# A timetable of its own for the first two batches, a fill through a 32-bit view, and the turn of the maxima behind the value product

### What does this kernel compute?

```python
# x (8, 512, 256), cond (8, 128)
# 1. a conditioned adapter: the weights are scaled and shifted for each batch
w_down = down_project * (cond @ down_gamma) + cond @ down_beta
w_up = up_project * (cond @ up_gamma) + cond @ up_beta
h = relu(x @ w_down) @ w_up + x
# 2. layer norm and causal attention, 16 heads of 16
q, k, v = split(layernorm(h) @ w_qkv.T)
x = x + softmax(causal(q @ k.T / 4)) @ v
# 3. a conditioned linear layer, then 8 experts (2 for each row) and a shared one
x = x + ffn(cond2(x))
```

### What does the change do?

The projections, stack loads and loads of rows get a table of their own for batches 0 and 1. V0 and V1 of batch 0 now stand behind the first scores, as do UP1, the norm and the transposes of batch 1. Rows of later batches are loaded at earlier steps, and the rest of x is loaded after DN of batch 0. The ones in `ks` are filled as 32-bit words of two bf16 ones, ahead of the fills of `vh`, which move to step -18; PE waits for the mask and the ones only at their first use. `shift_turn` is issued after `weigh_group`, not before it.

```diff
--- before.py
+++ after.py
@@ -30,7 +30,15 @@
 PROJECT = {"MD": -13, "MU": -12, "DN": -11, "UP0": -10, "UP1": -9, "LN": -4, "XH": -4, "XT0": -3, "XT1": -1,
            "QK0": 1, "QK1": 2, "QK2": 8, "V0": 9, "V1": 10, "QK3": 11}
 
-FIRST_OUT, FIRST_IN, SECOND_OUT, NEXT_ROWS = 3, 8, 12, -26 + 16
+FIRST_PROJECT = (
+    {"MD": -29, "MU": -28, "DN": -27, "UP0": -26, "UP1": -25, "LN": -20, "XH": -20, "XT0": -19, "XT1": -17,
+     "QK0": -15, "QK1": -14, "QK2": -8, "QK3": -5, "V0": 1, "V1": 2},
+    {"MD": -4, "MU": -3, "DN": -2, "UP0": -1, "UP1": 0, "LN": 2, "XH": 2, "XT0": 3, "XT1": 4,
+     "QK0": 5, "QK1": 6, "QK2": 8, "V0": 9, "V1": 10, "QK3": 11})
+
+FIRST_OUT, FIRST_IN, SECOND_OUT, NEXT_ROWS = 3, 8, 12, -24
+
+FIRST_STACKS = ((-13, -12, -4, -3), (7, 8, 12, 16))
 
 S_UNITS = (((3, 0),), ((2, 0), (0, 384)), ((1, 0),))
 
@@ -39,6 +47,9 @@
 T_UNITS = (((0, 0),), ((1, 0), (3, 384)), ((2, 0),))
 
 HEAD_LAG = 8
+
+
+TWO_ONES = float(np.array([0x3F803F80], np.uint32).view(np.float32)[0])
 
 
 def since(eng, semaphore, value):
@@ -145,6 +156,7 @@
     COL = 32
     LAG = HEAD_LAG
     RINGS = 3
+    CLEAR_AT = -18
     STACK = 9 * 16
 
     x1, ident, zeros, condt, wdec = k.x1, k.ident, k.zeros, k.condt, k.wdec
@@ -233,7 +245,11 @@
     at_step = {s: [] for s in STEPS}
     for n in range(B):
         for name, lead in PROJECT.items():
-            at_step[H * (n - 1) + lead].append((n, name))
+            at_step[FIRST_PROJECT[n][name] if n < 2 else H * (n - 1) + lead].append((n, name))
+    for s in STEPS:
+        at_step[s].sort(key=lambda entry: entry[0])
+    stack_steps = {n: FIRST_STACKS[n] if n < 2 else tuple(H * (n - 1) + lead for lead in (
+        FIRST_OUT, FIRST_IN, SECOND_OUT, H)) for n in range(B)}
 
     def shift_of(s):
 
@@ -265,6 +281,7 @@
 
         @block.sync
         def _(sp):
+            x_rows = x.rearrange("b (t p) d -> p (b t) d", p=P)
             sp.dma_start(condt[:], cond_t).then_inc(cond_in, 16)
             sp.dma_start(modw[:], mod_w).then_inc(modw_in, 16)
             sp.dma_start(downw[:], down.rearrange("(k p) n -> p k n", p=P)).then_inc(consts_in, 16)
@@ -272,10 +289,8 @@
             sp.dma_start(gam[:], gamma).then_inc(consts_in, 16)
             sp.dma_start(bet[:], beta).then_inc(consts_in, 16)
             sp.dma_start(xt, x_t[0].rearrange("(k p) s -> p k s", p=P)).then_inc(xt_in, 16)
-            x_rows = x.rearrange("b (t p) d -> p (b t) d", p=P)
             sp.dma_start(x1[:, 0:NQ], x_rows[:, 0:NQ]).then_inc(x_in, 16)
             sp.dma_start(wqkv[:], wqkv_t.rearrange("(k p) n -> p k n", p=P)).then_inc(wqkv_in, 16)
-            sp.dma_start(x1[:, NQ:], x_rows[:, NQ:]).then_inc(x_rest_in, 16)
 
             def half_out(n, half):
 
@@ -302,23 +317,23 @@
                     row += m * HD
 
             for s in STEPS:
-                n, left = divmod(s - FIRST_OUT + H, H)
-                if left == 0 and 0 <= n < B:
-                    half_out(n, 0)
-                n, left = divmod(s - FIRST_IN + H, H)
-                if left == 0 and 0 <= n < B:
-                    half_in(n, 0)
-                n, left = divmod(s - SECOND_OUT + H, H)
-                if left == 0 and 0 <= n < B:
-                    half_out(n, 1)
-                n, left = divmod(s, H)
-                if left == 0 and 0 <= n < B:
-                    half_in(n, 1)
-                n, left = divmod(s - NEXT_ROWS + H, H)
-                if left == 0 and 0 < n < B:
+                for n, (first_out, first_in, second_out, second_in) in stack_steps.items():
+                    if s == first_out:
+                        half_out(n, 0)
+                    if s == first_in:
+                        half_in(n, 0)
+                    if s == second_out:
+                        half_out(n, 1)
+                    if s == second_in:
+                        half_in(n, 1)
+                for n in range(1, B):
+                    if s != (1 if n == 2 else H * (n - 1) + NEXT_ROWS):
+                        continue
 
                     sp.wait_ge(proj_full, proj(n - 1, "DN") + 1)
                     sp.dma_start(xt, x_t[n].rearrange("(k p) s -> p k s", p=P)).then_inc(xt_in, 16)
+                    if n == 1:
+                        sp.dma_start(x1[:, NQ:], x_rows[:, NQ:]).then_inc(x_rest_in, 16)
                 i, h = divmod(s, H)
                 if i == 0 and h == 1:
                     sp.wait_ge(made, 6)
@@ -427,11 +442,11 @@
         def _(pe):
             pe.wait_ge(modw_in, 16)
             pe.wait_ge(ident_ready, 1)
-            pe.wait_ge(mask_ready, 2)
-            pe.wait_ge(ones_ready, 1)
 
             def scores(g, u):
                 i, h = divmod(g, H)
+                if g == 0 and u == 0:
+                    pe.wait_ge(mask_ready, 2)
                 if h % HALF == 0 and u == 0:
 
                     pe.wait_ge(stack_in[h // HALF], STACK * (i + 1))
@@ -447,6 +462,8 @@
                 last.then_inc(s_full, 1)
 
             def scores_by_key(g, u):
+                if g == 0 and u == 0:
+                    pe.wait_ge(ones_ready, 1)
                 if g % GH == 0 and u == 0:
 
                     q = g // GH
@@ -547,12 +564,12 @@
                         scores_by_key(s - LAG, u)
                 for n, name in at_step[s]:
                     project(n, name)
-                if shift_of(s) is not None:
-                    shift_turn(shift_of(s))
                 if weighed(s - 1) is not None:
                     fold_group(weighed(s - 1))
                 if weighed(s) is not None:
                     weigh_group(weighed(s))
+                if shift_of(s) is not None:
+                    shift_turn(shift_of(s))
 
 
         @block.scalar
@@ -625,12 +642,14 @@
         @block.vector
         def _(dve):
             v = nc.vector
-            for par in range(2):
-                v.memset(vh[par][:], 0.0).then_inc(v_cleared, 1)
-            dve.wait_ge(v_cleared, 2)
-            for par in range(2):
-                v.memset(vh[par][:, :, :, HD:HD + 1], 1.0).then_inc(v_cleared, 1)
-            v.memset(ks[KROWS:KROWS + SHIFT], 1.0).then_inc(ones_ready, 1)
+            def clear():
+                for par in range(2):
+                    v.memset(vh[par][:], 0.0).then_inc(v_cleared, 1)
+                dve.wait_ge(v_cleared, 2)
+                for par in range(2):
+                    v.memset(vh[par][:, :, :, HD:HD + 1], 1.0).then_inc(v_cleared, 1)
+
+            v.memset(ks[KROWS:KROWS + SHIFT].bitcast(F32), TWO_ONES).then_inc(ones_ready, 1)
             dve.wait_ge(x_in, 16)
 
             def maxima(g):
@@ -698,6 +717,8 @@
                                 ).then_inc(norm_ready, 1)
 
             for s in STEPS:
+                if s == CLEAR_AT:
+                    clear()
                 normal = [n for n, name in at_step[s] if name == "LN"]
                 for n in normal:
```

### What did one profiled run look like?

The page is one execution under the profiler, slowest core; times in us unless marked ns, Lnnn a source line. Parts: engine busy times, 40 slices in busy tenths (PEclk is TensorE's granted clock), DMA queues, the critical chain, the costliest instruction groups (busy, mean ns, idle before and its releaser), DMA issues. The chain is left out here.

```text
span 992.9 us, 15049 instructions
## 1 busy us (share of the span) xinstructions
PE 749.6 (75%) x4892; PEld 483.7 (49%) x4892; DVE 554.1 (56%) x1262; ACT 426.3 (43%) x934; POOL 401.6 (40%) x607
## 2 busy tenths in 40 slices
PE   2556679988899888998785877879685199999920
PEld 0223345544555445454453524434575188888820
DVE  5212566667576666676664713634674056666645
ACT  0101145544455444554453542724663066666610
POOL 1211245335453453534431332644777434444420
PEclk9755899999999999999997978959798589999975
DMA  7053716445364552644527006122000113333269
GB/s 241 0 116 76 137 33 132 67 86 114 66 133 66 97 111 56 135 65 97 102 65 204 2 1 182 72 67 79 20 24 25 50 54 97 91 97 92 86 206 334
DMA packets 82356, 93.78 MB, mean 94 GB/s; under 512 B 39087, under 2 KB 71000, under 8 KB 79082
## 3 DMA queue, kind: packets, MB, share of 16 engines
q1 hardware_dynamic: 69482, 76.69, 33.3%
q0 software_dynamic: 5504, 11.54, 3.3%
q10 hardware_dynamic: 7296, 4.59, 1.5%
HBM read 61.73 MB, written 30.67 MB: 93 GB/s over the span
## 5 line engine op out<-in xcount | busy, mean ns | idle before, releaser
L640 DVE TENSOR_REDUCE nmax<-s_b 128x1 f32<-128x512 f32 (+3 forms) x512 | 213.3, 481 | 105.8 <-PE s_b L445 105.8
L568 ACT ACTIVATE probs_t<-t_b 128x512 f32<-128x512 f32 (+1 forms) x384 | 180.1, 526 | 184.2 <-PE t_b L457 183.0
L1362 PE MATMUL ebank<-ew_hi,split 128*128 (+1 forms) x624 | 151.8, 307 | 12.4 <-DVE x L1536 6.4
L441 PE MATMUL s_b<-ks,qs 96*128 96x512 bf16 (+3 forms) x512 | 141.7, 305 | 6.0 <-DVE nmax L640 4.6
L457 PE MATMUL t_b<-qs,ks 99*128 99x512 bf16 (+3 forms) x512 | 132.4, 304 | 9.9 <-DMA qs<-shift_p 9.1
L404 POOL TENSOR_SCALAR_AFFINE_SELECT probs_t<-probs_t 128x384 f32<-128x384 f32 x128 | 67.0, 523 | 178.2 <-ACT probs_t L568 178.2
L1362 PEld LDWEIGHTS ebank<-ew_hi,split 128*128 128x128 f32 (+1 forms) x624 | 108.8, 193 | 29.8 <-issue 19.7
L481 PE MATMUL ot_b<-probs_t,vh 128*32 128x512 f32 (+3 forms) x1024 | 93.4, 504 | 30.3 <-POOL probs_t L407 20.1
L1339 POOL DMA_INDIRECT yr_d<-arena x72 | 69.0, 959 | 98.8 <-DVE arena L1566 96.7
L445 PE MATMUL s_b<-causal,ident_b 128*128 128x128 bf16 x512 | 100.2, 222 | 0.0
L390 POOL TENSOR_TENSOR arena<-arena,zeros 128x512 bf16<-128x512 f32 x32 | 33.2, 1038 | 164.6 <-DVE arena L684 164.6
(11 more groups left out here) (190 smaller groups left out, 1272.0 us busy)
## 6 DMA issues: line engine op xcount, KB each, us to landing
stack_d<-arena SPq DMA_DIRECT2D x16, 768.0 KB, 4.2
qs<-stack_d SPq DMA_DIRECT2D x96, 128.0 KB, 4.6
arena<-yr_d SPq DMA_DIRECT2D x16, 512.0 KB, 10.5
arena<-in_w_dram SPq DMA_DIRECT2D x9, 704.0 KB, 4.5
ks<-stack_d SPq DMA_DIRECT2D x16, 384.0 KB, 7.8
arena<-disp_d SPq DMA_DIRECT2D x36, 128.0 KB, 2.6
arena<-in_x_t_dram SPq DMA_DIRECT2D x8, 512.0 KB, 5.6
ks<-stack_d SPq DMA_DIRECT2D x16, 256.0 KB, 8.5
```

The source lines that it names most:

```text
L441: nc.tensor.matmul(s_b[u][:, at:at + (qt + 1) * P], qs[0:KROWS, ring(g), g % HALF, qt * P:(qt + 1) * P], ks[0:KROWS, ring(g), g % HALF, 0: ...
L568: nc.scalar.activation(probs_t[:, group % 2, g % GH, u * S:u * S + m], t_b[u][:, 0:m], ACT.Exp).then_inc(exp_done, 1)
L640: v.tensor_reduce(nmax[:, g // GH % 2, g % GH * NQ + qt:g % GH * NQ + qt + 1], s_b[u][:, at:at + (qt + 1) * P], AX_X, ALU.max, negate=True ...
L1362: last = nc.tensor.matmul(y_b(n), h(c, m), w[0:m, bass.ds(e, 1), c, :].rearrange("p a n -> p (a n)"), start=c == 0 and i == 0, stop=c == F ...
```

### How fast was the old version?

| | |
|---|---|
| time, median of 3 | 989.51 us (988.06 to 996.59) |
| profiled execution | 994.68 us, span 992.9 us |
| PE busy | 749.6 us (75%) |
| DVE, ACT, POOL busy | 554.1, 426.3, 401.6 us |
| row maxima on DVE, L640 | 213.3 us, 512 of 481 ns |
| exponentials on ACT, L568 | 180.1 us, 384 of 526 ns |
| value product on PE, L481 | 93.4 us, 1024 of 504 ns |
| PE busy from 227 to 287 us | 52.66 of 60 us |

### What happened to the run time?

New time over old: 0.9666, so faster.

The changed kernel takes 957.49 us (median of 4 runs, 955.57 to 960.13) against 989.26 us for the kernel before on the same chip: a ratio of 0.9666, 95% interval 0.9613 to 0.9718, 31.8 us less. The profiled execution took 960.13 us, its span is 958.3 us.

What follows compares the result with a forecast made beforehand. The prediction saw PE, DVE and ACT working in turn until the first score, then PE as tightest engine. Its sum was 989.5 - 30 (start) - 9 (turn) = 950 us, 8 in 10 between 939 and 963.

Steps and rivals of the forecast that it cites:

- start gain: From launch through the first eight steps: earlier first projection and first score, less pay-back, net 30 us.
- the turn of the maxima: In steady work: PE's eviction waits ahead of it, some 13 us, hide behind the value product; net 9 us.
- The start: Before the first score: first projection near 5 us instead of 18.72, first score near 55, 38 us earlier.
- The stack: Before the first score: leaves at 37 instead of 50.05 us, returns without a 512 KB load ahead of it.
- Pay-back in the first steps: First eight steps: 6 us of moved matmuls, about 7 us of projection waits, less 5.15 us for x_t.
- moved matmuls: Projections of batches 0 and 1 moved behind the first score, costing 6 us in the first eight steps.
- waits between projections: First eight steps: projections that now share a step wait on each other, about 7 us.
- 5.15 us wait for x_t: PE's wait for x_t in the kernel before, which the earlier load was to remove.
- DVE's later split: Four DVE operations, 1.2 us, come after the value product, not beside it, costing some 4 us in all.
- The way to slower: Later split exposes 1.3 us in each of 32 groups, 42 us, about 993 us; slower by over 1%: chance 0.01.

### Why was the prediction right, and where it was wrong?

**In all.** The forecast was 950 us (939 to 963), from a start gain of 30 us net and 9 us from the turn of the maxima. The kernel takes 957.49 us. The time lies in the range; the term for the turn came to nothing. In the profiled pair the change has gained 25.9 us at the end of attention, and 8.7 us more arise in stages that it does not touch. The start gain alone, 989.3 - 25.9 = 963.4 us, would lie just outside the range, so by this pair it was partly luck that the time lies inside.

**Main cause.** The kernel is faster because PE begins, and the first score comes, earlier: 4.54 us against 18.72 us, and 55.68 us against 93.44 us. Put alone into the kernel before, the new start (fills reordered, waits moved to their first use) took the time from 988.27 to 969.81 us, 18.5 us less. All of the change but the turn took 958.42 us, so the timetable and the loads brought 11.4 us more; these two were not taken apart. The turn's new place brought the last 0.9 us, less than the runs can tell.

**The start.** It was said that the first projection waits only for the fill of the ones and would start near 5 us, the first score near 55 us; they came at 4.54 and 55.68 us. The stack was forecast to leave at 37 us and left at 39.36. Up to the first score the kernel with the turn put back has the same code, and its trace reached that score at 52.27 us: so one trace gives such a time to some 3 us only. The fill through the 32-bit view takes 5.18 us (forecast 5.2 us), but the view is not what pays: with the 16-bit fill of 10.30 us at its new place the kernel took 956.71 us. The order of the fills and the place of PE's wait pay.

**Pay-back in the first steps.** The forecast was 8 us: 6 us of moved matmuls, 7 us of waits between projections, less a 5.15 us wait for x_t. That wait did go. From first score to first fold the stretch grew from 55.09 to 66.84 us, 11.75 us. PE's busy time in it grew from 42.23 to 54.44 us, 12.2 us; the time in which PE was idle for other reasons than x_t grew by 4.7 us, from 7.7 to 12.4 us, which the 5.15 us of x_t more than cancel. The mechanism was right, and the mis-sized term is the matmuls: 12.2 us, not 6, since much of them ran at half clock (mean 0.77 against 0.87). With the turn alone put back the same stretch took 62.96 us, 7.9 us more than before, with 50.51 us of PE busy at a mean of 0.83; with the turn behind it took 66.84 us in two traces, both at 0.77. So 3.9 us of the excess are time at half clock, and they stand in the two traces with the turn behind at every group and no added matmuls. The net lead, 26 us at the first fold, was forecast as 30.

**The turn of the maxima.** It was said that PE's waits for an eviction ahead of the turn, 13 us in all, would hide behind the value product, with 4 us lost to DVE's later split. The waits did vanish and the split cost next to nothing: in the whole trace PE's waits for DVE's maxima are 4.6 us before and 3.9 us after, and those for the transfer of the split maxima 9.1 and 10.4 us. The step that failed is the tacit one, that PE's speed stays the same. A full batch took 61.2 to 62.0 us at a mean granted clock of 0.97 before, and 61.2 to 61.7 us at 0.94 after. In one trace with the new order (and the fill of the ones in 16-bit elements), batches took 58.4 us at 1.00, 60.0 us at 0.97 and 61.7 us at 0.94. With some unneeded matmuls ahead of the value products that wait for POOL, the clock stayed at 1.00 and the kernel took 936.19 us with the turn behind and 945.06 us with it ahead (0.9484 and 0.9576 of the kernel before on the same chip): 8.9 us. So the saving exists, and is handed back as time at half clock. That its size is the 9 us of the forecast is partly luck. The forecast took 4 us off 13 us for DVE's split; at full clock, in five batches, 10.5 us of waits ahead of the turn went, 7.9 us came back as longer waits of the value products for POOL, and PE's busy time fell by 0.8 us a batch, for which no run here gives the reason.

Where the clock falls is shown, but only in part why. With the turn behind, nothing breaks PE's wait ahead of the value product: the waits there grew from 2.9 to 3.3 us (POOL's queue behind QK3's split) and from 0.7 and 1.3 us on either side of the turn to 2.1 us in one piece (with MU). A value product took 2.36 us at full clock, and 3.84 and 4.49 us after waits of 2.34 and 3.34 us:

```profile
144.24 3.84 PE L498 MATMUL ot_b<-probs_t,vh 128*32 128x512 f32 x32 [2.34 <-issue]
```

```profile
237.53 4.49 PE L498 MATMUL ot_b<-probs_t,vh 128*32 128x512 f32 x32 [3.34 <-POOL probs_t L422]
```

The length of these waits does not settle it. With the turn behind the value product only at the step with QK2 they were as short as before, 2.9 and 1.3 us, and the clock was 0.94 in most batches all the same, with 4.05 us for a value product after a wait of 1.26 us. In the trace with batches at 1.00 a value product after 3.34 us of waiting took 2.36 us.

The Trainium skill, TensorE: Matmul & The Clock Gate, section "HAM oscillation — how this bites in real kernels", describes the same pattern for waits on a DMA: a wait lets the clock fall, and the work behind it starts slow each time the loop comes round. This case's traces agree in the main, with a POOL queue in place of the DMA: 0.92 to 0.97 in the full batches with the waits, save two at 1.00, and 1.00 in every one once the waits were filled in part.

My first explanation of the lost gain, that the turn had run free inside POOL's waits and now stood after them, was wrong as to size. With the turn behind the value product only at the step with QK2 the kernel took 957.50 us where that theory asked for 950; at a clock of 0.97 its batch took 59.75 us, beside 60.02 us with the turn behind throughout, 0.3 us and not 1.1.

**The way to slower**, that DVE's later split would expose 1.3 us in each of 32 groups, did not happen.

**What stays open.** Why the clock falls in one batch and not in another with the same waits is not known. The lead grows from 25.9 us at the end of attention to 34.6 us at the end of the span, in stages that the change doesn't touch. Six of these 8.7 us arise in the routing stage, where TensorE ran at half clock from 644 to 674 us before and for 17 us after:

```profile
644.00:674.00 30.00, 24.78 (x40) 11.03 (x38) 11.05 (x23) 7.33 (x16) 14.03 (x24) 0.50 0.23 72
```

```profile
618.00:635.00 17.00, 11.06 (x19) 4.77 (x18) 10.38 (x22) 3.19 (x7) 10.16 (x22) 0.51 0.15 43
```

From the last fold to the end, eight profiled kernels with this same code took 386.4 to 395.1 us; the two ends are the kernels after and before, and the kernel with the turn behind at one step only took 395.1 us as well. The order of changes and tails shows no link, and the kernel with the 16-bit fill in the new order reached its last fold at 563.26 us, 8.7 us sooner than the changed kernel. With one trace of each kernel I can't say how much of the 31.8 us of the medians comes from there.

### What carries over to other kernels?

A wait at the head of an engine's program for something that it first uses much later costs the whole start: look at what each first instruction truly needs before making the awaited work faster. And before counting a removed TensorE wait as gained, read the granted clock of the stretch: if other waits remain in the loop, the gain can be lost as time at half clock, and useless matmuls inside an unavoidable wait can be worth more than the reordering: here a ratio of 0.9576 against 0.9692 with the old order of the turn, where the reordering alone brought 0.9 us. Compare stretches of equal clock to see what an edit does in itself.

### What did the hardware show that I had not expected?

- Some 15 unneeded matmuls in each of six batches took the changed kernel from a ratio of 0.9666 to 0.9484 of the kernel before, each on its own chip, some 18 us. PE's busy time in a batch was 54.96 us, beside 54.1 to 54.9 us with none, because all of it ran at 2.4 GHz (granted clock 1.00).
- A value product ran wholly or mostly at half clock (3.5 to 4.5 us in place of 2.36) behind waits of PE of 1.26, 2.34 and 3.34 us between stretches of dense work. The same waits do not always do it: 2.36 us were also measured after waits of 1.26, 2.34 and 3.34 us.
- One order of instructions ran through batches of 58.4 to 61.7 us in a single execution, so a difference of 5% between two batches says nothing of the code until their clocks are set side by side.
